# Diagonals of B ahead of the split, a second product for chunk 2, the norm's diagonal on ScalarE, and other load orders in the head

## The chip, the cores and the metric

The kernel runs on the 8 cores of one Trainium2 chip. Every core has its own 4 images (64 tokens) and reads all the weights; the cores don't talk to each other. The time is that of the slowest core on the device, in microseconds. Engines are written as in the profile: PE is TensorE, PEld its weight loads, DVE VectorE, ACT ScalarE, POOL GpSimd, SP SyncE.

## What is computed

Patches of 16x16x3 are projected to 192 numbers per token; then come four layers of a Mamba block with a norm after it, then a norm over the sum with the tokens, a mixture of 8 experts with the best two per token, and a last norm.

```python
h = _L0_tok_ref(x, L0_tok_W, L0_tok_b)          # patches @ W.T + b
for l in range(4):                              # _L0_attn_ref
    xin, z = split(x @ inw[l].T)                # 192 -> 2 x 384
    xc = silu(causal_conv4(xin) + convb)
    dt, Bs, Cs = split(xc @ xpw[l].T)           # 12, 16, 16
    dt = softplus(dt @ dtw[l].T + dtb)
    dA = exp(dt * A);  dBu = (dt * xc) * Bs     # 384 x 16 states
    h_t = dA_t * h_{t-1} + dBu_t;  y_t = h_t . C_t
    y = (y + xc * Dp) * silu(z)
    x = layernorm(y @ outw[l].T) * g[l] + b[l] + x
h = layernorm(h + x)
h = layernorm(h + moe(h))                       # router, top 2 of 8, gelu
```

## The kernel before

Each engine has one program written out by hand, and semaphores order them; there is no scheduler, so the order on an engine is the order in the code. Within a layer the work goes like this, with the names that matter here.

PE multiplies `xT` by `in_w` (`in_proj_conv`, `in_proj_gate`, L361). DVE and ACT do the convolution and Silu, three chunks of 128 channels, to `xc`. `x_proj` (L384) multiplies the three chunks by `xpw_sb` into `psB` bank 1: rows 0 to 11 are the low-rank part of dt, rows 32 to 127 three copies of B and C. DVE's `x_proj_out` copies out of it `dtlow` (L810), all rows to `BCf` (L811), and, from `b_tokens` on PE (L400), `BT` (L813). `dt_proj` (L393) makes the argument of softplus in `psX2`. The softplus is a sum on PE of `xabs` (L407), `lnw` (L410) and `rest` (L412) with the identity as weights; ACT makes `xabs`, `zexp` and `lnw` (L672 to L676), DVE makes `wm1` and `rest` (L818, L820), and DVE reads the sum to `dt` (L822) and multiplies `u = dt * xc` (L916).

POOL meanwhile does `split_parts` (L1021 to L1029: five instructions that cut `BCf` into three bf16 parts in `BCs`) and then `diag_B` (L1036: `BT` times the identity into `Bd`, 64 x 512). PE's `B_rows` and `C_rows` (L439) spread `BCs`, and `outer` (L433) multiplies the transposed `u` (`uT`, copied by ACT at L696 after two units of decay) by `Bd`. Then DVE scans, POOL and DVE multiply by C, PE adds (`y_sum`, L466), DVE gates, and PE's `out_proj` (L478) follows.

The norm: DVE's statistics to `mv` (L864), on ACT `norm_scale` (Ln at L714 to `lnv`, Exp at L716 to `rstd`), on DVE `cent` (L879) and `rdiag`, the diagonal of `rstd` (L884), and on PE `norm_out` (L503), which multiplies `cent` by `rdiag` and adds it to the residual in the same bank.

`keep_busy(n)` (L517) is n products of zeros, 512 columns each, with no use for the result; they fill PE's waits. `BUSY` gives n by place.

The head: SP issues the loads of `tok_w` in halves, then `in_w` of layer 0 in halves; ACT's queue issues the patches in halves, `eye`, `tok_b` and the small ones. Waits on the progress of DVE's memsets (`pads_set`, `dA_zero`, L889 to L898) put them apart in time. All loads of SP share one queue, those of ACT another.

Of the kernel before, what the change touches and what calls it, by code (L numbers as in the profile page):

```python
# [6 lines left out]

# [5 lines left out]
LAYERS = 4  # L15
# [61 lines left out]

BUSY = dict(tok=8, tok_half=3, tok_T=1, in_first=2, x_proj=0, abs=2, softplus=1, uT=2, norm=4, in_proj=1, hT=15, logits=4)

# [4 lines left out]
def tower_program(nc, patches, tok_w, tok_b, in_w, xp_w, dt_w, out_w, lngb, gtok, smalls, a_log,  # L84
# [8 lines left out]
    with ctx:  # L93
# [6 lines left out]
        def sem(name):  # L100
            return ctx.enter_context(nc.semaphore(name))
# [143 lines left out]
        ld_in = [sem(f"ld_in{l}") for l in range(LAYERS)]  # L245
        ld_gate, ld_xp = sem("ld_gate"), sem("ld_xp")
        ld_pat = [sem(f"ld_pat{half}") for half in range(2)]
        ld_lay = [sem(f"ld_lay{l}") for l in range(LAYERS)]
# [8 lines left out]
        xc_done, z_done, xd_done = sem("xc_done"), sem("z_done"), sem("xd_done")  # L257
        dtlow_done, bc_mm, bcf_done = sem("dtlow_done"), sem("bc_mm"), sem("bcf_done")
        bc_hi, rem_done, bc_mid, rem2_done, bc_lo = (sem("bc_hi"), sem("rem_done"), sem("bc_mid"),
# [23 lines left out]
        dsum_done, y2_mm, fin_done, out_done = sem("dsum_done"), sem("y2_mm"), sem("fin_done"), sem("out_done")  # L283
        MISC = 4
        LDLAY, LDFFN, LDEXP = 16 * 3, 16 * 7, 16 * 10
# [6 lines left out]
        with nc.Block() as block:  # L292

            @block.sync
            def _(sp):
                sp.dma_start(tokw_sb[:, 0:PC // 2, :], tok_w[:, 0:PC // 2, :]).then_inc(ld_tok[0], 16)
                sp.wait_ge(pads_set, 3)
                sp.dma_start(tokw_sb[:, PC // 2:PC, :], tok_w[:, PC // 2:PC, :]).then_inc(ld_tok[1], 16)
                sp.wait_ge(dA_zero, 2)
                sp.dma_start(inw_sb[:, 0, :, 0:DI], in_w[0][:, :, 0:DI]).then_inc(ld_in[0], 16)  # L300
                sp.wait_ge(ld_tok[0], 16)
                sp.dma_start(inw_sb[:, 0, :, DI:2 * DI], in_w[0][:, :, DI:2 * DI]).then_inc(ld_gate, 16)
# [39 lines left out]
            def _(pe):  # L342
                def tok():

                    for half in range(2):
                        if half == 1:
                            keep_busy(BUSY["tok_half"])
                        pe.wait_ge(ld_pat[half], 16)
                        pe.wait_ge(ld_tok[half], 16)
                        for j in range(half * PC // 2, (half + 1) * PC // 2):  # L350
                            mm = pe.matmul(tok_out, pat_sb[:, j, :], tokw_sb[:, j, :], start=(j == 0), stop=(j == PC - 1))
                    mm.then_inc(tok_mm, 1)
                    pe.wait_ge(ld_eye, 16)
# [26 lines left out]
                def x_proj(l):  # L380

                    for c in range(C):
                        pe.wait_ge(xc_done, C * l + c + 1)
                        mm = pe.matmul(psB[:, 1, 0:PAD], xpw_sb[:, l, c, :], xc[:, c, :],  # L384
                                       start=(c == 0), stop=(c == C - 1))
                    mm.then_inc(bc_mm, 1)
                    b_tokens(l)
                    dt_proj(l)

                def dt_proj(l):  # L390
# [255 lines left out]
            def _(act):  # L646
# [57 lines left out]
                def gain_copy(l):  # L704
# [3 lines left out]
                    act.activation(gain_sb[:, :], psO[0:NTOK, 0:D], ACT.Copy).then_inc(gain_done, 1)  # L708

                def norm_scale(s):  # L710

                    act.wait_ge(mv_done, s + 1)
                    act.wait_ge(misc_set, MISC)
                    act.activation(lnv[:, :], mv[:, 1:2], ACT.Ln, bias=eps_col[0:NTOK, :]).then_inc(lnv_done, 1)  # L714
                    act.wait_ge(lnv_done, s + 1)
                    act.activation(rstd[:, :], lnv[:, :], ACT.Exp, scale=-0.5).then_inc(rstd_done, 1)  # L716


                act.dma_start(pat_sb[:, 0:PC // 2, :], patches[:, 0:PC // 2, :]).then_inc(ld_pat[0], 16)
                act.preload_act_table_set("silu_and_others")  # L720
                act.wait_ge(pads_set, 3)
                act.dma_start(pat_sb[:, PC // 2:PC, :], patches[:, PC // 2:PC, :]).then_inc(ld_pat[1], 16)
                act.dma_start(ident[:, :], eye).then_inc(ld_eye, 16)
                act.dma_start(tokb_sb[:, :], tok_b).then_inc(ld_tokb, 16)
                act.wait_ge(ld_tok[0], 16)
                act.dma_start(sm_sb[:, :, :, :], smalls).then_inc(ld_sm, 16)
# [3 lines left out]
                for k in range(2):  # L730
                    act.wait_ge(tokT_mm, k + 1)
                    act.activation(xT[:, 0, k, 0:NTOK], nT[k], ACT.Identity,
                                   bias=tokb_sb[:, k:k + 1]).then_inc(xT_done, 1)
                act.wait_ge(dA_zero, 3)
                for l in range(LAYERS):
                    for c in CONV_ACT:
                        conv_last_tap(l, c)
                    silus(l)
                    softplus(l)
                    if l == 0:  # L740
                        decay_rates()
                    for step, i in ACT_ORDER:
                        dict(D=decay, K=C_copy, V=u_copy)[step](l, i)
                    if l < LAYERS - 1:
                        gain_copy(l)
                    norm_scale(l)
                    if l < LAYERS - 1:
                        act.preload_act_table_set("silu_and_others")
# [37 lines left out]
            def _(dve):  # L786
# [21 lines left out]
                def x_proj_out(l):  # L808
                    dve.wait_ge(bc_mm, l + 1)
                    dve.tensor_scalar(dtlow[0:RANK, 0:NTOK], psB[0:RANK, 1, 0:NTOK], 0.5, None, ALU.mult).then_inc(dtlow_done, 1)  # L810
                    dve.tensor_copy(BCf[:, :], psB[:, 1, 0:NTOK]).then_inc(bcf_done, 1)  # L811
                    dve.wait_ge(bT_mm, l + 1)
                    dve.tensor_copy(BT[:, :], bT_out).then_inc(BT_done, 1)  # L813

                def softplus_out(l):
# [50 lines left out]
                def normalize(s, dst, src, done):  # L866
                    dve.wait_ge(rstd_done, s + 1)
                    dve.wait_ge(mv_done, s + 1)
                    dve.tensor_scalar(dst, src, mv[:, 0:1], rstd[:, :], ALU.subtract,
                                      ALU.mult).then_inc(done, 1)  # L870
# [11 lines left out]
                def scale_out(l):  # L882
                    dve.wait_ge(rstd_done, l + 1)
                    dve.tensor_scalar(rdiag[:, :], ident[0:NTOK, 0:NTOK], rstd[:, :], None, ALU.mult).then_inc(rdiag_done, 1)  # L884
                    for k in range(2):
                        dve.wait_ge(nT_mm, 2 * l + k + 1)
                        dve.tensor_copy(xT[:, l + 1, k, 0:NTOK], nT[k]).then_inc(xT_done, 1)  # L887
# [6 lines left out]
                dve.memset(dtlow[0:32, :], 0.5).then_inc(pads_set, 1)  # L894
                for third in range(3):
                    dve.memset(dA[:, third * NST * CT // 3:(third + 1) * NST * CT // 3], 0.0).then_inc(dA_zero, 1)
                dve.memset(eps_col[:, :], EPS).then_inc(misc_set, 1)
                dve.memset(hpad[NTOK:2 * NTOK, :], 0.0).then_inc(misc_set, 1)  # L898
                dve.wait_ge(tok_mm, 1)
                for k in range(2):  # L900
                    half = slice(k * DK, (k + 1) * DK)
                    dve.tensor_copy(xt0[:, half], tok_out[:, half]).then_inc(xt0_done, 1)
                dve.wait_ge(ld_eye, 16)
                for o in range(2):
                    dve.tensor_copy(ident2[o * NTOK:(o + 1) * NTOK, :],
                                    ident[o * NTOK:(o + 1) * NTOK, o * NTOK:(o + 1) * NTOK]).then_inc(misc_set, 1)
# [22 lines left out]
                dve.wait_ge(cent_done, LAYERS)  # L929
                dve.wait_ge(rstd_done, LAYERS)  # L930
                dve.wait_ge(res_mm, 1)
# [84 lines left out]
            def _(pool):  # L1016
# [136 lines left out]
```

## Time and profile before

| | us |
|---|---|
| median of 3 runs | 138.58 (138.44 to 139.91) |
| the profiled execution | 138.36 |
| its span, slowest core | 136.6 |
| span of all cores | 134.8 to 136.6 |

| engine | busy us | share | instructions |
|---|---|---|---|
| PE | 121.9 | 89% | 871 |
| PEld | 87.4 | 64% | 871 |
| DVE | 86.6 | 63% | 215 |
| ACT | 66.7 | 49% | 199 |
| POOL | 56.2 | 41% | 85 |

The span runs from the first to the last instruction of a core. The profiler takes one execution; the time of an execution is a little longer than its span. Line numbers (L412) are those of the kernel before. A matmul in fp32 appears as two entries, x2 is one product. The time of a timeline's entry is that of the merged group, from its first start to its last end, and the ends of matmuls are modelled, so neighbours on PE overlap. "Idle before" says what ended the wait of the engine.

### The profile page before, as it was taken

To read this page: it belongs to the slowest core of one execution; us is meant where nothing else is said; L and a number is where in the kernel's file an instruction comes from. 1 tells how busy PE (TensorE), PEld (TensorE's weight loads), DVE (VectorE), ACT (ScalarE), POOL (GpSimd) and SP (SyncE) were. 2 spreads that over 40 slices of the span, in tenths; PEclk is the share of its full clock that TensorE was granted. 3 is DMA by queue.
4 is the path that set the end of the run, shared out by engine and by line. 5 is a ranking of instruction groups with operands and counts; after the bars stand their busy time and mean duration, and the time that the engine had idled before them with its cause. 6 is when DMAs were issued, how large, how long until landed. Compare 5 with 4: busy or idle time off the path is not lost.

```text
span 136.6 us, 2559 instructions; the slowest of 8 cores (134.8 to 136.6 us)
## 1 busy us (share of the span) xinstructions
PE 121.9 (89%) x871; PEld 87.4 (64%) x871; DVE 86.6 (63%) x215; ACT 66.7 (49%) x199; POOL 56.2 (41%) x85
## 2 busy tenths in 40 slices
PE   7987987998998799899879989987999999999960
PEld 2437756894875689577568957855985444456740
DVE  6525379984636999454699935459993658826121
ACT  3013759821673983167398406739840244606201
POOL 7001559960145997014599702359980000000000
PEclk9999999999999999999999999999999999999998
DMA  3782898000039499999999999600000000000000
GB/s 110 165 175 82 240 281 216 2 2 0 0 115 223 123 216 197 313 292 278 279 281 281 270 257 266 179 19 0 5 0 0 0 5 0 0 0 0 5 0 14
DMA packets 8212, 16.70 MB, mean 122 GB/s; under 512 B 1964, under 2 KB 4584, under 8 KB 8200
## 3 DMA queue, kind: packets, MB, share of 16 engines
q1 hardware_dynamic: 7256, 16.22, 46.2%
q10 hardware_dynamic: 944, 0.32, 1.2%
q8 instruction: 7, 0.11, 0.3%
q14 instruction: 5, 0.04, 0.1%
HBM read 16.49 MB, written 0.05 MB: 121 GB/s over the span
## 4 chain that ended last, share of the span: by engine, by line
PE 68%; DVE 13%; ACT 9%; DMA 5%; issue 3%; DVEq 0%
PE psY L466 17%; PE psY L608 6%; DMA inw_sb<-in_in_w_dram 5%; PE psX L433 5%; PE psZ L361 4%; PE psO L478 3%; ACT dA L685 3%; DVE rest L820 3%; PE psC L361 3%; PE psB L384 3%; PE psB L433 3%; PE psX L393 3%; PE psC L588 2%; PE psB L588 2%; PE psZ L433 2%
## 5 line engine op out<-in xcount | busy, mean ns | idle before, releaser
L466 PE MATMUL psY<-hs,ident 128*128 128x192 f32 x128 | 24.2, 338 | 0.1
L1053 POOL TENSOR_TENSOR hs<-hs,Cb 128x384 f32<-128x384 f32 x24 | 23.3, 996 | 0.0
L466 PEld LDWEIGHTS psY<-hs,ident 128*128 128x128 f32 x128 | 20.3, 189 | 2.2 <-DVE hs L851 0.7
L685 ACT ACTIVATE dA<-dt,na_sb 128x60 f32<-128x60 f32 x72 | 17.8, 330 | 7.7 <-DVE dt L822 7.7
L1044 POOL TENSOR_TENSOR dtA<-dt,na_sb 128x384 f32<-128x384 f32 x20 | 16.8, 863 | 5.3 <-DVE dt L822 5.3
L517 PE MATMUL psY<-zeros 128*128 128x512 bf16 x60 | 18.1, 414 | 1.0 <-DVE zeros L889 1.0
L714 ACT ACTIVATE lnv<-mv,eps_col 64x1 f32<-64x1 f32 x6 | 1.8, 294 | 27.6 <-DVE mv L864 27.6
L842 DVE TENSOR_TENSOR_SCAN hs<-dA,psX 128x384 f32<-128x384 f32 x12 | 11.2, 936 | 0.5
L842 DVE TENSOR_TENSOR_SCAN hs<-dA,psZ 128x384 f32<-128x384 f32 x12 | 11.3, 942 | 0.4
L691 ACT ACTIVATE dA<-dtA 128x360 f32<-128x360 f32 x20 | 9.5, 497 | 2.5 <-POOL dtA L1044 2.3
L517 PEld LDWEIGHTS psY<-zeros 128*128 128x128 bf16 x60 | 5.8, 105 | 6.5 <-issue 2.5
L1062 POOL TENSOR_TENSOR xTb<-xT,lngb_sb 96x128 f32<-96x128 f32 x4 | 1.6, 395 | 17.4 <-DVE xT L887 17.4
L608 PE MATMUL psY<-wo_sb,hs 128*64 128x192 f32 x96 | 8.5, 329 | 0.0
L842 DVE TENSOR_TENSOR_SCAN hs<-dA,psB 128x384 f32<-128x384 f32 x8 | 7.5, 940 | 0.1
L608 PEld LDWEIGHTS psY<-wo_sb,hs 128*64 128x64 f32 x96 | 6.6, 137 | 1.3 <-issue 0.5
L759 ACT ACTIVATE dA<-hb 128x384 f32<-128x384 f32 x8 | 4.1, 522 | 6.9 <-DVE hb L950 6.6
L433 PE MATMUL psX<-Bd,uT 128*128 128x128 f32 x48 | 7.0, 281 | 0.0
L1070 POOL TENSOR_TENSOR xd<-xc,sm_sb 128x192 f32<-128x192 f32 x4 | 2.0, 511 | 11.4 <-ACT xc L658 11.4
L433 PE MATMUL psB<-Bd,uT 128*128 128x128 f32 x24 | 3.7, 291 | 3.3 <-ACT uT L696 2.4
L433 PEld LDWEIGHTS psX<-Bd,uT 128*128 128x128 f32 x48 | 6.0, 191 | 1.0 <-issue 1.0
L478 PE MATMUL psO<-outw_sb,yg 128*64 128x192 f32 x24 | 4.7, 331 | 1.5 <-DVE yg L859 1.5
L361 PE MATMUL psZ<-xT,inw_sb 96*128 96x128 f32 x48 | 6.0, 275 | 0.0
(167 smaller groups left out, 228.7 us busy)
## 6 DMA issues: line engine op xcount, KB each, us to landing
wo_sb<-in_wo_dram SPq DMA_DIRECT2D x8, 576.0 KB, 15.9
wia_sb<-in_wi_dram SPq DMA_DIRECT2D x8, 288.0 KB, 14.3
inw_sb<-in_in_w_dram SPq DMA_DIRECT2D x3, 576.0 KB, 6.6
bi_sb<-in_bi_dram SPq DMA_DIRECT2D x2, 768.0 KB
wib_sb<-in_wi_dram SPq DMA_DIRECT2D x16, 96.0 KB, 13.9
outw_sb<-in_out_w_dram SPq DMA_DIRECT2D x4, 288.0 KB, 4.2
xpw_sb<-in_xp_w_dram SPq DMA_DIRECT2D x4, 192.0 KB
wia_sb<-in_wi_dram SPq DMA_DIRECT2D x8, 96.0 KB, 14.4
```

What stands on the lines that cost most here:

```text
L361: return pe.matmul(dst, inw_sb[:, l % 2, k, e * 128:(e + 1) * 128], xT[:, l, k, :], start=(k == 0), stop=(k == 1))
L433: mm = pe.matmul(by_state(dBu(i), i)[:, c, :, :], uT[:, c, :], Bd[:, n0:n0 + NU[i], :], start=True, stop=True)
L466: mm = pe.matmul(y_in, ident[:, :], by_state(unit(hs, i), i)[:, :, n, :], start=False, stop=last, skip_group_check=True)
L478: mm = pe.matmul(psO[0:NTOK, 0:D], yg[:, c, :], outw_sb[:, l, c, :], start=(c == 0), stop=(c == C - 1))
L517: pe.matmul(bank[:, :], zeros[:, :], zeros[:, 0:1].to_broadcast([128, 512]), start=True, stop=True)
L588: mm = pe.matmul(up_bank[p % 2][half][o * NTOK:(o + 1) * NTOK, 0:HALF], hT[:, 0, 0:NTOK], wia_sb[:, 2 * p + o, half * HALF:(half + 1) * HA ...
L608: mm = pe.matmul(down[o * NTOK:(o + 1) * NTOK, :], hgT[:, p % 2, f, o * NTOK:(o + 1) * NTOK], wo_sb[:, 2 * p + o, f, :], start=(p == 0 and ...
L685: a = act.activation(seqs(by_state(unit(dA, i), i)[:, c, n, :])[:, :, 1:T], seqs(dt[:, c, :])[:, :, 1:T], ACT.Exp, scale=na_sb[:, l, c, U0 ...
L691: act.activation(seqs(unit(dA, i))[:, :, 1:T], seqs(unit(dtA, i))[:, :, 1:T], ACT.Exp).then_inc(dA_done, 1)
L842: dve.tensor_tensor_scan(unit(hs, i), unit(dA, i), dBu(i), 0.0, ALU.mult, ALU.add).then_inc(scan_done, 1)
L1044: pool.tensor_tensor(by_state(unit(dtA, i), i), dt[:, :, :].unsqueeze(2).to_broadcast([128, C, n, NTOK]), na_sb[:, l, :, n0:n0 + n].unsque ...
L1053: pool.tensor_tensor(by_state(unit(hs, i), i), by_state(unit(hs, i), i), Cb[:, m0:m0 + n, :].unsqueeze(1).to_broadcast([128, C, n, NTOK]), ...
```

## The change

Three things are changed.

In every layer `x_proj` multiplies chunk 2 first by only 32 columns of weights (a new semaphore `low_mm` releases `dtlow`), and by all 128 after `dt_proj`; the second product adds again to rows 0 to 31, which nobody reads any more. DVE copies `BT` before `BCf`, and POOL does `diag_B` before `split_parts`.

In the norms behind layers 0 to 2 ACT's second Exp writes `rdiag` directly: its input is `dmask`, -0.5 on the diagonal and -200 off it, its scale is `lnv` and its bias half the logarithm of `VAR_SCALE`. DVE's `rdiag` product goes, and `keep_busy` there has 3 products instead of 4.

In the head SP issues both halves of `tok_w` at once, ACT the patches in one load with `eye` and `tok_b` behind it; `dA` is cleared in two halves instead of three thirds, and `in_w` goes out behind the first; the gate half of `in_w` and the small loads wait for the patches. PE begins with 12 `keep_busy` products instead of 8, and the 3 between the halves of the token product go.

```diff
-BUSY = dict(tok=8, tok_half=3, tok_T=1, ... norm=4, ...)
+BUSY = dict(tok=12, tok_T=1, ... norm=3, ...)
...
             def _(sp):
-                sp.dma_start(tokw_sb[:, 0:PC // 2, :], tok_w[:, 0:PC // 2, :]).then_inc(ld_tok[0], 16)
-                sp.wait_ge(pads_set, 3)
-                sp.dma_start(tokw_sb[:, PC // 2:PC, :], tok_w[:, PC // 2:PC, :]).then_inc(ld_tok[1], 16)
-                sp.wait_ge(dA_zero, 2)
+                for half in range(2):
+                    js = slice(half * PC // 2, (half + 1) * PC // 2)
+                    sp.dma_start(tokw_sb[:, js, :], tok_w[:, js, :]).then_inc(ld_tok[half], 16)
+                sp.wait_ge(dA_zero, 1)
                 sp.dma_start(inw_sb[:, 0, :, 0:DI], in_w[0][:, :, 0:DI]).then_inc(ld_in[0], 16)
-                sp.wait_ge(ld_tok[0], 16)
+                sp.wait_ge(ld_pat, 16)
                 sp.dma_start(inw_sb[:, 0, :, DI:2 * DI], in_w[0][:, :, DI:2 * DI]).then_inc(ld_gate, 16)
...
                     for half in range(2):
-                        if half == 1:
-                            keep_busy(BUSY["tok_half"])
-                        pe.wait_ge(ld_pat[half], 16)
+                        if half == 0:
+                            pe.wait_ge(ld_pat, 16)
                         pe.wait_ge(ld_tok[half], 16)
...
                 def x_proj(l):
-                    for c in range(C):
+                    for c in range(C - 1):
                         pe.wait_ge(xc_done, C * l + c + 1)
-                        mm = pe.matmul(psB[:, 1, 0:PAD], xpw_sb[:, l, c, :], xc[:, c, :],
-                                       start=(c == 0), stop=(c == C - 1))
-                    mm.then_inc(bc_mm, 1)
+                        pe.matmul(psB[:, 1, 0:PAD], xpw_sb[:, l, c, :], xc[:, c, :], start=(c == 0), stop=False,
+                                  skip_group_check=True)
+                    pe.wait_ge(xc_done, C * (l + 1))
+                    pe.matmul(psB[0:32, 1, 0:PAD], xpw_sb[:, l, C - 1, 0:32], xc[:, C - 1, :], start=False, stop=True,
+                              skip_group_check=True).then_inc(low_mm, 1)
                     b_tokens(l)
                     dt_proj(l)
+                    pe.matmul(psB[:, 1, 0:PAD], xpw_sb[:, l, C - 1, :], xc[:, C - 1, :], start=False, stop=True,
+                              skip_group_check=True).then_inc(bc_mm, 1)
...
+                def norm_diag(l):
+                    act.wait_ge(mv_done, l + 1)
+                    act.wait_ge(misc_set, MISC)
+                    act.activation(lnv[:, :], mv[:, 1:2], ACT.Ln, scale=VAR_SCALE, bias=veps_col[:, :]).then_inc(lnv_done, 1)
+                    act.wait_ge(lnv_done, l + 1)
+                    act.activation(rdiag[:, :], dmask[:, :], ACT.Exp, scale=lnv[:, :], bias=root_col[:, :]).then_inc(rdiag_done, 1)
...
-                act.dma_start(pat_sb[:, 0:PC // 2, :], patches[:, 0:PC // 2, :]).then_inc(ld_pat[0], 16)
-                act.preload_act_table_set("silu_and_others")
-                act.wait_ge(pads_set, 3)
-                act.dma_start(pat_sb[:, PC // 2:PC, :], patches[:, PC // 2:PC, :]).then_inc(ld_pat[1], 16)
+                act.dma_start(pat_sb[:, :, :], patches).then_inc(ld_pat, 16)
                 act.dma_start(ident[:, :], eye).then_inc(ld_eye, 16)
                 act.dma_start(tokb_sb[:, :], tok_b).then_inc(ld_tokb, 16)
-                act.wait_ge(ld_tok[0], 16)
+                act.preload_act_table_set("silu_and_others")
+                act.wait_ge(ld_pat, 16)
                 act.dma_start(sm_sb[:, :, :, :], smalls).then_inc(ld_sm, 16)
...
-                    norm_scale(l)
-                    if l < LAYERS - 1:
+                    if l == LAYERS - 1:
+                        norm_scale(l)
+                    else:
+                        norm_diag(l)
                         act.preload_act_table_set("silu_and_others")
...
                 def x_proj_out(l):
-                    dve.wait_ge(bc_mm, l + 1)
+                    dve.wait_ge(low_mm, l + 1)
                     dve.tensor_scalar(dtlow[0:RANK, 0:NTOK], psB[0:RANK, 1, 0:NTOK], 0.5, None, ALU.mult).then_inc(dtlow_done, 1)
-                    dve.tensor_copy(BCf[:, :], psB[:, 1, 0:NTOK]).then_inc(bcf_done, 1)
                     dve.wait_ge(bT_mm, l + 1)
                     dve.tensor_copy(BT[:, :], bT_out).then_inc(BT_done, 1)
+                    dve.wait_ge(bc_mm, l + 1)
+                    dve.tensor_copy(BCf[:, :], psB[:, 1, 0:NTOK]).then_inc(bcf_done, 1)
...
                 def scale_out(l):
-                    dve.wait_ge(rstd_done, l + 1)
-                    dve.tensor_scalar(rdiag[:, :], ident[0:NTOK, 0:NTOK], rstd[:, :], None, ALU.mult).then_inc(rdiag_done, 1)
...
-                for third in range(3):
-                    dve.memset(dA[:, third * NST * CT // 3:(third + 1) * NST * CT // 3], 0.0).then_inc(dA_zero, 1)
+                for half in range(2):
+                    dve.memset(dA[:, half * NST * CT // 2:(half + 1) * NST * CT // 2], 0.0).then_inc(dA_zero, 1)
                 dve.memset(eps_col[:, :], EPS).then_inc(misc_set, 1)
+                dve.memset(veps_col[:, :], VAR_SCALE * EPS).then_inc(misc_set, 1)
+                dve.memset(root_col[:, :], 0.5 * math.log(VAR_SCALE)).then_inc(misc_set, 1)
...
                 dve.wait_ge(ld_eye, 16)
+                dve.tensor_scalar(dmask[:, :], ident[0:NTOK, 0:NTOK], -0.5 - OFF_DIAGONAL, OFF_DIAGONAL, ALU.mult,
+                                  ALU.add).then_inc(misc_set, 1)
...
                     skip_term(l)
+                    diag_B(l)
                     split_parts(l)
-                    diag_B(l)
```

## Rows read from the trace of the kernel before

**Rows 1.** Head of the page (span) and TensorE's granted clock in 40 slices.

```profile
span 136.6 us, 2559 instructions; the slowest of 8 cores (134.8 to 136.6 us)
...
PEclk9999999999999999999999999999999999999998
```

**Rows 2.** Timeline of PE: start us, us, engine, line, operation, count [idle before <-releaser].

```profile
18.54 0.59 PE L412 MATMUL psX<-rest,ident 128*128 128x192 f32 x2 [0.42 <-DVE rest L820]
...
39.52 0.94 PE L393 MATMUL psX<-dtlow,dtw_sb 128*128 128x128 f32 x6
40.29 0.60 PE L517 MATMUL psY<-zeros 128*128 128x512 bf16 x2
40.87 0.59 PE L407 MATMUL psX<-xabs,ident 128*128 128x192 f32 x2
...
41.66 0.59 PE L410 MATMUL psX<-lnw,ident 128*128 128x192 f32 x2
42.68 0.59 PE L412 MATMUL psX<-rest,ident 128*128 128x192 f32 x2 [0.42 <-DVE rest L820]
...
46.04 0.94 PE L433 MATMUL psB<-Bd,uT 128*128 128x128 f32 x6 [0.81 <-ACT uT L696]
```

**Rows 3.** Timeline of ACT, DVE and PE at the norm behind layer 0.

```profile
33.82 0.20 ACT L716 ACTIVATE rstd<-lnv 64x1 f32<-64x1 f32 x1
...
34.06 0.25 DVE L884 TENSOR_SCALAR rdiag<-ident,rstd 64x64 f32<-64x64 f32 x1
...
34.45 0.35 PE L503 MATMUL psZ<-rdiag,cent 64*96 64x64 f32 x2 [0.24 <-DVE rdiag L884]
```

**Rows 4.** Timeline of DVE in layer 1.

```profile
39.32 0.20 DVE L811 COPY BCf<-psB 128x64 f32<-128x64 f32 x1
...
41.54 1.08 DVE L820 TENSOR_TENSOR rest<-zexp,wm 128x192 f32<-128x192 f32 x1
...
43.69 0.36 DVE L916 TENSOR_TENSOR u<-dt,xc 128x192 f32<-128x192 f32 x1
```

**Rows 5.** Timeline of POOL in layer 1.

```profile
39.59 0.24 POOL L1021 CAST BCs<-BCf 128x64 bf16<-128x64 f32 x1 [0.40 <-DVE BCf L811]
...
41.27 1.13 POOL L1036 TENSOR_TENSOR Bd<-ident,BT 64x512 f32<-64x512 f32 x1
43.74 3.37 POOL L1044 TENSOR_TENSOR dtA<-dt,na_sb 128x384 f32<-128x384 f32 x4 [1.33 <-DVE dt L822]
```

**Rows 6.** Instructions of L384: count, ns min/median/max, first and last start, shape.

```profile
L384 PEld LDWEIGHTS psB<-xc,xpw_sb x24: 186/189/192, 13.6 to 87.0; 128*128 128x128 f32 x24
```

**Rows 7.** Timeline of ACT in layer 1.

```profile
41.25 0.36 ACT L676 ACTIVATE lnw<-zexp 128x192 f32<-128x192 f32 x1
```

**Rows 8.** Instructions of L651 and L658, ns min/median/max.

```profile
L651 ACT ACTIVATE acc<-psC,sm_sb x4: 404/404/405, 12.2 to 84.6; 128x64 f32<-128x64 f32 x4
...
L658 ACT ACTIVATE xc<-acc x12: 256/256/258, 13.2 to 86.6; 128x64 f32<-128x64 f32 x12
```

**Rows 9.** Chain of waits of the slowest core: start us, us, what.

```profile
4.25 6.68 DMA inw_sb<-in_in_w_dram
```

**Rows 10.** Timeline of DVE and PE in the head.

```profile
2.23 0.91 DVE L896 MEMSET dA<- 128x1024 f32 x1 [0.16 <-issue]
...
1.00 3.59 PE L517 MATMUL psY<-zeros 128*128 128x512 bf16 x8 [1.00 <-DVE zeros L889]
```

**Rows 11.** Half a microsecond of the head: length, engines' busy time, PEclk, DMA share, GB/s.

```profile
3.50:4.00 0.50, 0.50 (x3) 0.15 (x1) 0.50 (x1) 0.00 (x0) 0.00 (x0) 1.00 0.18 28
```

**Rows 12.** Chain of waits of core 1.

```profile
8.13 1.19 PE psO L351 x6
...
10.62 0.98 PE psC L361 x8
```

**Rows 13.** The two halves of `tok_w`, slowest core.

```profile
DMA to landing us min/median/max: 3.3/4.1/4.9
```

**Rows 14.** `smalls`, core 2.

```profile
DMA to landing us min/median/max: 5.1/5.1/5.1
```

More of the change, by code:

```diff
@@ L10 @@
+import math
 import concourse.bass as bass
@@ L30 @@
 A_LOG_MAX = 80.0
+VAR_SCALE = 2e5
+OFF_DIAGONAL = -200.0
 E = 8
@@ L75 @@
 CONV_ACT = [c for c in range(C) if c not in CONV_DVE]
-BUSY = dict(tok=8, tok_half=3, tok_T=1, in_first=2, x_proj=0, abs=2, softplus=1, uT=2, norm=4, in_proj=1, hT=15, logits=4)
+BUSY = dict(tok=12, tok_T=1, in_first=2, x_proj=0, abs=2, softplus=1, uT=2, norm=3, in_proj=1, hT=15, logits=4)
 SM_CONVW, SM_CONVB, SM_DP = 0, 4, 5
@@ L134, in tower_program @@
         eps_col = sb("eps_col", [128, 1])
+        veps_col = sb("veps_col", [NTOK, 1])
+        root_col = sb("root_col", [NTOK, 1])
+        dmask = sb("dmask", [NTOK, NTOK])
         xT = sb("xT", [DK, LAYERS, 2, PAD])
@@ L245, in tower_program @@
         ld_in = [sem(f"ld_in{l}") for l in range(LAYERS)]
-        ld_gate, ld_xp = sem("ld_gate"), sem("ld_xp")
-        ld_pat = [sem(f"ld_pat{half}") for half in range(2)]
+        ld_gate, ld_xp, ld_pat = sem("ld_gate"), sem("ld_xp"), sem("ld_pat")
         ld_lay = [sem(f"ld_lay{l}") for l in range(LAYERS)]
@@ L257, in tower_program @@
         xc_done, z_done, xd_done = sem("xc_done"), sem("z_done"), sem("xd_done")
-        dtlow_done, bc_mm, bcf_done = sem("dtlow_done"), sem("bc_mm"), sem("bcf_done")
+        low_mm, dtlow_done, bc_mm, bcf_done = sem("low_mm"), sem("dtlow_done"), sem("bc_mm"), sem("bcf_done")
         bc_hi, rem_done, bc_mid, rem2_done, bc_lo = (sem("bc_hi"), sem("rem_done"), sem("bc_mid"),
@@ L283, in tower_program @@
         dsum_done, y2_mm, fin_done, out_done = sem("dsum_done"), sem("y2_mm"), sem("fin_done"), sem("out_done")
-        MISC = 4
+        MISC = 7
         LDLAY, LDFFN, LDEXP = 16 * 3, 16 * 7, 16 * 10
@@ L733, in _ @@
                                    bias=tokb_sb[:, k:k + 1]).then_inc(xT_done, 1)
-                act.wait_ge(dA_zero, 3)
+                act.wait_ge(dA_zero, 2)
                 for l in range(LAYERS):
@@ L866, in normalize @@
                 def normalize(s, dst, src, done):
-                    dve.wait_ge(rstd_done, s + 1)
+                    dve.wait_ge(rstd_done, s - LAYERS + 2)
                     dve.wait_ge(mv_done, s + 1)
@@ L929, in _ @@
                 dve.wait_ge(cent_done, LAYERS)
-                dve.wait_ge(rstd_done, LAYERS)
+                dve.wait_ge(rstd_done, 1)
                 dve.wait_ge(res_mm, 1)
```

## The prediction, made before the change was run

> **What bounds the kernel now.** I read the head of the page first. The slowest core's span is 136.6 us, the others lie down to 134.8, and TensorE's granted clock is at full level in nearly every slice [rows 1]. The profiled execution took 138.36 us, so 1.76 us lie around the span; the median of the runs shown is 138.58, 0.22 more. Then the chain of waits over the whole span: it is a head of 10.93 us, four layers of 24.1 us each (L412 of the first two starts at 18.54 and 42.68 [rows 2]), and the experts. It is mostly PE work in order, so I looked for the places where PE stands still on it, with the timelines engine by engine. In a layer there are three: between the softplus sums (0.42 us on `rest` [rows 2]), before the outer products (0.81 us on `uT` [rows 2]), and at the norm [rows 3]. All layers repeat these pieces within 0.05 us, so I read layer 1 and multiply.
>
> The reader should see one oddity. `rest` is a DVE tensor_tensor of 128x192 with two SBUF sources and takes 1.08 us; `u` is the same form and takes 0.36 [rows 4]. `rest` begins at 41.54 while POOL is inside `Bd` (41.27 for 1.13, so to 42.40) and ends at 42.62, 0.22 after `Bd` [rows 4, 5]. It does so in all four layers. So `rest` is held up by POOL's `Bd`, costs 0.72 us more than it needs, and PE's L412 waits for it.
>
> **The port in the skill.** This row says that DVE stood still under one POOL instruction. The Trainium skill, SBUF — State Buffer, Who interferes with whom, states that a DVE instruction with two SBUF inputs and a GpSimd instruction that reads SBUF exclude each other for one whole instruction, whichever comes first. By that rule `rest` can be held by one instruction of the split, not by five; the trace of before agrees for one instruction and has no case of several in a row.
>
> **Change 1: `diag_B` ahead of the split, chunk 2 in two parts.** New order, in layer 1's old times.
> The 32-column product takes the place of the 128-column one before `dtlow`. Moving columns stay the same, only two weight loads of 189 ns [rows 6] get smaller. Bounds are nothing and about 0.1 us; I take 0.05.
> `BT` needs no `BCf` copy ahead of it now and is done by about 39.75, so `Bd` runs from 39.8 to 40.95 (1.13 [rows 5]), when DVE has no work with two SBUF sources.
> The full product of chunk 2 comes after `dt_proj`: two passes. The six passes of L393 plus what follows start 39.52 to 40.29, so 0.13 to 0.15 us a pass and 0.3 for two [rows 2]. They start at 40.25, end their issue at 40.55 and are drained by about 40.7. The `BCf` copy (0.20 [rows 4]) ends at 40.9, well before DVE is wanted for `wm1` at about 41.2.
> The split then starts on POOL at 41.0, directly behind `Bd`. It took 39.59 to 41.27 = 1.68 us with its handovers [rows 5], so it ends by 42.7, or 42.85 if it lets `rest` in once. `rest` wants to start at 41.49; if the split's subtraction holds the port (0.3 us, about 41.3 to 41.6), it ends at 41.85 to 41.9. That is 0.7 us earlier than 42.62.
> Now PE is late next, because the two passes lie ahead of its softplus work. From 40.55: two keep_busy at 0.22 each (0.60 for two that overlap [rows 2], and half of the head's 0.43 a start, below) to 40.98; the sum of `xabs`, 0.43 (its 0.59 less the 0.16 by which the end modelled for it overlaps the next entry), to 41.41; one keep_busy, 0.22 and a little, to 41.66; `lnw` is ready then (old end 41.61 [rows 7], 0.05 earlier now); its sum, 0.43, to 42.1. So L412 starts at 42.1 instead of 42.68: 0.58 us. If the drain of L393 (to 40.46) has to be counted as well, it is 42.25 and 0.43 us; if PE hides the two passes fully, `rest` bounds, at 41.95, and it is 0.73. I take 0.55 per layer, **2.2 us** for four, bounds 1.7 and 2.9.
> Who waits for the moved split: `B_rows`, which starts behind L412's issue, at 42.68 + 0.43 = 43.11, now. It will be wanted at 42.55 and get its input at 42.75 to 42.9, so PE waits 0.2 to 0.35. Covered: with 24 small products behind it, `u_transposes` starts by about 43.8 and ends by 44.3, while the outer products wait for `uT`, which ACT copies only after seven decay instructions (PE idles 0.81 us up to 46.04 [rows 2]); shifted by 0.55 that is still 1.2 us behind the transposes. Without that cover each 0.1 us of split would cost 0.1. `dtA` on POOL starts at 43.74 with `dt` [rows 5], so at 43.2 now, behind the end of the split at 42.85: no loss, 0.3 us of room.
>
> **Change 2: the diagonal of the norm on ACT.** Now: `rstd` at 33.82, `rdiag` on DVE 34.06 to 34.31, PE at 34.45 [rows 3]. The second Exp now writes `rdiag` itself, 64x64 with a scale and a bias from columns. That form is not in the trace. Nearest: 0.256 us for 64 columns without such operands, 0.404 for 64 columns with both, from PSUM [rows 8]. It is nearest to the second, 0.40. Then `rdiag` is ready at 34.22 instead of 34.31: 0.1 us, bounds 0.05 and 0.24, three times: **0.3 us**. keep_busy loses one of four, 0.22 us, so PE is free before 34.1. The table load behind it starts 0.2 later and has more than 0.8 us of room before the next layer's convolution. The last layer and both later norms keep the old form.
>
> **Change 3: the head.** The slowest core waits for `in_w`: issued 4.25 behind two thirds of the `dA` memset, 6.68 us to landing at 10.93 [rows 9]. A third takes 0.91 us from 2.23 [rows 10]; a half takes 1.36, so the issue comes at 3.65, 0.6 earlier. The second halves of the token loads no longer wait for the small memsets that end ahead of 2.23 and go out at about 1.1 and 0.75. The DMA engines were only 18% busy from 3.5 to 4.0 us [rows 11]; that hole of 0.4 us is filled. Since they are near 90% busy afterwards, the bytes ahead of `in_w` set its landing: between 0.4 (the hole) and 0.9 us earlier, so 10.0 to 10.5.
> On PE: eight keep_busy take 3.59 [rows 10], 0.43 a start, the 1.2 GHz level, though the clock row gives full level there too [rows 1]; twelve end at about 6.1, or 5.8 if the clock rises among them. Core 1 started its last six token passes at 8.13, when late patches landed, and in_proj at 10.62, 2.49 later [rows 12]. With six more passes (1.12) in_proj is 3.6 us behind the token start: 9.7. The first loads land 3.3 to 4.9 us after issue [rows 13], so at 4 to 6; with all at once I expect the last by 6. So `in_w` still ends last in the slowest core, at about 10.3: **0.7 us**, bounds 0 and 1.3.
> The small loads (`smalls`, `lngb`, `sel`) go out behind the whole of the patches, near 5.6, where they went behind the first half of `tok_w`. In core 2 `smalls` took 5.1 us to land [rows 14], so 10.7; the convolution wants it behind the first products of in_proj, some tenths after 10.3. I take nothing, but by little room: a later landing is part of the head's lower bound.
> The small memsets and `dmask` lie on DVE while it waits for the token product or for in_proj: nothing.
>
> **Sum.** 2.2 + 0.3 + 0.7 = 3.2 us. 138.36 - 3.2 = 135.2 for an execution like the profiled one; from the median, 138.58 - 3.2 = **135.4 us**.
>
> **Rivals.**
> *Only half arrives (0.15).* Either PE counts the drain and more between the sums, so the layers give 0.3 each (1.2 us), or the head gives nothing because `in_w` is late anyway. 1.2 + 0.3 + 0.3 = 1.8: 136.8 us. For it: 90% busy DMA engines in the head, and PE becomes the bound between the sums. Against: the 0.42 us idle of PE before L412 holds the two passes.
> *POOL does not let DVE in (0.08).* The five instructions of the split follow each other within 0.1 us. If `rest` waits for all, it ends at 42.7 + 0.22 = 42.9, L412 starts at 42.95: +0.27 a layer, +1.1 in all, less 0.3 and 0.7: 138.7 us, no change. For it: the trace has no case of a gap that DVE used. Against: each instruction of the split waits for a semaphore of the one before, so the port is free in between. The quoted rule speaks against it as well.
> *The clock falls (0.05), the slower side.* With one keep_busy less at each norm and a new wait at `B_rows`, PE falls to its 1.2 GHz level. A keep_busy start costs 0.43 there and 0.22 at 2.4 GHz, so work takes twice its time. If each fall lasts as long as the eight starts of the head, 3.6 us, it costs 1.8; the second fall turns the 3.2 us of gain into a loss, and one at each of the three changed norms gives 135.4 + 5.4 = 140.8 us. Against: the new gaps are 0.1 us longer at the norm and 0.35 at `B_rows`, both below the 0.81 us behind which the products of today keep their short durations [rows 2].
>
> *More than that (0.02).* PE hides the two passes fully and `in_w` lands in time: 2.9 + 0.3 + 1.3 = 4.5, so 134.1 us or below.
>
> **Numbers.** My forecast, 135.4, has 0.70, own range 134.3 to 136.4 (layers 1.7 to 2.9, head 0.2 to 1.1). To leave out no more than two in ten, the range takes in the half case: 134.2 to 137.3. About 1% is what a measurement of this kernel can tell from no change. Faster by over 1% (under 137.2): 0.70 + 0.02 + most of the half case = 0.84. Within 1%: the port rival and the rest of the half case, 0.11. Slower: 0.05.
>
> **What would show it.** `rest` at 0.35 to 0.45 us, starting with `wm1`'s end, and L412 following L410 with no idle; `Bd` before the split on POOL; a layer of 23.45 us instead of 24.1; ACT's `rdiag` at 0.40 and PE's norm product 0.1 earlier; in_proj of layer 0 at 9.7 to 10.5 in all cores. Wrong if `rest` stays above 0.7, if `dtA` or `uT` ends its idle later than I say, if `smalls` ends a wait of DVE, or if the clock row shows less than 0.9 in a layer.

## The result, and the profile after

The changed kernel takes 134.36 us in the median (133.99 to 134.74, 4 runs) against 138.51 for the kernel before in the same measurement. The ratio is 0.968, 95% interval 0.962 to 0.974: 4.2 to 4.4 us less, where 3.2 were forecast. Some executions of every kernel run in a slower state, with a lower granted clock in one or more cores; the ratios leave these out, the medians don't. A second measurement, on the chip of the last three experiments, gives 134.12 us and 0.970 (0.966 to 0.974).

The page of the changed kernel, its head and the granted clock:

```profile
span 132.7 us, 2564 instructions; the slowest of 8 cores (131.0 to 132.7 us)
...
PEclk9999999999999999999999999999999999999997
```

136.6 us have become 132.7 [rows 1], and the clock row is as before but for its last slice. The chain of waits through layer 1, from the narrow product of chunk 2 to `dt`:

```profile
37.21 0.41 PE psB L392 x2
37.61 0.45 PE psO L409 x6
38.06 0.86 PE psX L402 x6
38.92 0.22 PE psB L396 x2
39.15 0.43 PE psY L526 x2
39.58 0.35 PE psX L416 x2
39.93 0.22 PE psY L526
40.15 0.57 PE psX L419 x2
40.72 0.34 PE psX L421 x2
41.09 0.36 DVE dt L840
```

Between `dt_proj` (L402) and `dt` the chain now runs over PE alone, without ACT or DVE; before it went over `xabs`, `zexp`, `wm1` and `rest`. In-order PE work that is back to back looks like the bound; an experiment below shows that it isn't. The timelines of the same stretch, PE first, then DVE, then POOL:

```profile
37.99 0.94 PE L402 MATMUL psX<-dtlow,dtw_sb 128*128 128x128 f32 x6
...
39.42 0.52 PE L416 MATMUL psX<-xabs,ident 128*128 128x192 f32 x2
...
40.13 0.59 PE L419 MATMUL psX<-lnw,ident 128*128 128x192 f32 x2
40.56 0.49 PE L421 MATMUL psX<-rest,ident 128*128 128x192 f32 x2
41.21 0.41 PE L448 MATMUL psB<-BCs,selb 128*128 128x64 bf16 x8 [0.16 <-POOL BCs L1049]
...
43.82 0.94 PE L442 MATMUL psB<-Bd,uT 128*128 128x128 f32 x6 [0.80 <-ACT uT L705]
```

```profile
39.18 0.23 DVE L831 COPY BCf<-psB 128x64 f32<-128x64 f32 x1 [0.93 <-PE psB L396]
39.72 0.26 DVE L836 TENSOR_SCALAR wm<-zexp 128x192 f32<-128x192 f32 x1 [0.31 <-ACT zexp L683]
40.01 0.36 DVE L838 TENSOR_TENSOR rest<-zexp,wm 128x192 f32<-128x192 f32 x1
```

```profile
38.33 1.04 POOL L1056 TENSOR_TENSOR Bd<-ident,BT 64x512 f32<-64x512 f32 x1 [0.59 <-DVE BT L829]
39.47 0.24 POOL L1041 CAST BCs<-BCf 128x64 bf16<-128x64 f32 x1
...
40.92 0.23 POOL L1049 CAST BCs<-rem 32x64 bf16<-32x64 f32 x1
```

`rest` takes 0.36 us instead of 1.08 [rows 4]. `Bd` runs from 38.33 to 39.37, when DVE has nothing to do with two SBUF sources, and the split from 39.47 to 41.15. L421, the sum of `rest`, starts 0.43 us behind L419 with no idle; before there was 0.42 of it [rows 2]. `B_rows` waits 0.16 us for the split, and the outer products still wait 0.80 us for `uT`: the cover is there.

The norm (ACT, then PE):

```profile
32.10 0.29 ACT L723 ACTIVATE lnv<-mv,veps_col 64x1 f32<-64x1 f32 x1 [5.20 <-DVE mv L882]
32.42 0.44 ACT L725 ACTIVATE rdiag<-dmask,root_col,lnv 64x64 f32<-64x64 f32 x1
...
33.01 0.35 PE L512 MATMUL psZ<-rdiag,cent 64*96 64x64 f32 x2 [0.41 <-ACT rdiag L725]
```

`rdiag` takes 0.44 us, 0.04 more than the nearest row [rows 8], so the norm product starts 0.91 us behind the start of `lnv` (32.10), where it was 0.95 (33.50 to 34.45 [rows 3]).

The head, chain of the slowest core, and the landing of the two halves of layer 0's `in_w` in the same core:

```profile
1.21 6.77 DMA tokw_sb<-in_tok_w_dram
...
10.52 0.98 PE psC L366 x8
```

```profile
DMA to landing us min/median/max: 5.0/5.2/5.4
```

A half of `tok_w` ends last there, not `in_w` [rows 9]: issued at 1.21 it lands 6.77 us later, and in_proj starts at 10.52, behind the token product. `in_w` is issued at 3.71 and lands by 9.1.

Where the 3.86 us between the two profiled executions' chains lie:

| stretch | before | after | gained |
|---|---|---|---|
| start to in_proj of layer 0 | 10.97 | 10.52 | 0.45 |
| layer 0 | 24.33 | 23.33 | 1.00 |
| layer 1 | 24.12 | 23.30 | 0.82 |
| layer 2 | 24.12 | 23.30 | 0.82 |
| layer 3 to its out_proj | 20.43 | 19.66 | 0.77 |
| out_proj to the last instruction | 29.81 | 29.81 | 0.00 |

The before and after columns are each one execution, its slowest core. In layer 0, 0.18 of the 1.00 belong to the head: the first eight in_proj passes take 0.98 us behind a full queue and took 1.16 behind the wait for `in_w`. So the head gave 0.63, the norms 3 x 0.04 = 0.12, and change 1 some 0.78 in each layer, 3.1 in all.

### The profile page after: what moved, and what is told of

The parts are those of the page before. It is cut to its first block, busy times and chain, and to the rows that moved or that the text cites. A ratio compares the mean times of both kernels' runs of the same rounds, so it can differ in the third digit from the quotient of the medians.

```text
span 132.7 us, 2564 instructions; the slowest of 8 cores (131.0 to 132.7 us)
## 1 busy us (share of the span) xinstructions
PE 119.1 (90%) x877; PEld 86.8 (65%) x877; DVE 83.4 (63%) x214; ACT 67.4 (51%) x199; POOL 55.9 (42%) x85
## 4 chain that ended last, share of the span: by engine, by line
PE 76%; ACT 8%; DVE 6%; DMA 5%; issue 2%; SPq 0%; DVEq 0%
PE psY L475 18%; PE psY L617 6%; DMA tokw_sb<-in_tok_w_dram 5%; PE psX L442 5%; PE psY L526 4%; PE psZ L366 4%; PE psO L487 4%; ACT dA L694 3%; PE psC L366 3%; PE psB L442 3%; PE psX L402 3%; PE psC L597 2%; PE psB L597 2%; PE psZ L442 2%; PE psX L419 2%
## 5 line engine op out<-in xcount | busy, mean ns | idle before, releaser
L526 PE MATMUL psY<-zeros 128*128 128x512 bf16 x58 | 17.6, 417 | 1.0 <-DVE zeros L905 1.0
L723 ACT ACTIVATE lnv<-mv,veps_col 64x1 f32<-64x1 f32 x3 | 0.9, 294 | 15.6 <-DVE mv L882 15.6
L731 ACT ACTIVATE lnv<-mv,eps_col 64x1 f32<-64x1 f32 x3 | 0.9, 294 | 12.1 <-DVE mv L882 12.1
```

The costliest lines, as they stand in the source:

```text
L526: pe.matmul(bank[:, :], zeros[:, :], zeros[:, 0:1].to_broadcast([128, 512]), start=True, stop=True)
```

## The experiments

All ratios are against the kernel before, measured beside each group of experiments on the same chip. "A layer" is layer 1, from in_proj to in_proj in the chain of waits; it is 24.12 us before.

| kernel | ratio (95%) | a layer |
|---|---|---|
| e_swap | 0.980 (0.975 to 0.985) | 23.47 |
| e_chain | 0.978 (0.974 to 0.982) | 23.34 |
| e_norm | 1.002 (0.998 to 1.005) | 24.08 |
| e_head | 0.996 (0.993 to 0.999) | 24.15 |
| e_bd_halves | 0.988 (0.980 to 0.996) | 23.71 |
| e_twopart | 0.994 (0.989 to 0.998) | 23.94 |
| e_abs0 | 0.964 (0.959 to 0.968) | 23.31 |
| e_abs4 | 0.972 (0.967 to 0.977) | 23.46 |
| e_after_again | 0.970 (0.966 to 0.974) | 23.31 |
| e_gate_late | 0.973 (0.969 to 0.977) | |
| e_inw_pat | 0.980 (0.973 to 0.986) | |
| e_tok8 | 0.981 (0.976 to 0.986) | |

**The two lines of POOL alone.** Kernel before, and:

```diff
-                    split_parts(l)
                     diag_B(l)
+                    split_parts(l)
```

> The kernel before with one edit: POOL does diag_B ahead of split_parts; x_proj stays in one part, head and norm stay. Theory A (the port: `rest` waits for the whole of Bd, and nothing else of change 1 matters much): `rest` falls from 1.08 to about 0.36 us, the layer from 24.12 to about 23.4 us, -2.8 us in all. It lacks what the narrow product of chunk 2 gives (0.1 a layer as measured between L392 and L402 of the changed kernel). Rival B (the gain needs the two-part product, since the split otherwise lies elsewhere or PE is bound): less than -1.5 us. Rival C (DVE gets no gap inside the split): `rest` stays above 0.7 us.

DVE, then POOL, in layer 1 of this kernel:

```profile
41.46 0.33 DVE L818 TENSOR_SCALAR wm<-zexp 128x192 f32<-128x192 f32 x1 [1.46 <-ACT zexp L674]
41.82 0.36 DVE L820 TENSOR_TENSOR rest<-zexp,wm 128x192 f32<-128x192 f32 x1
```

```profile
40.07 1.03 POOL L1036 TENSOR_TENSOR Bd<-ident,BT 64x512 f32<-64x512 f32 x1 [0.67 <-DVE BT L813]
...
41.37 0.31 POOL L1023 TENSOR_TENSOR rem<-BCf,BCs 128x64 f32<-128x64 f32 x1
```

`rest` is down to 0.36 us, and the layer by 0.65 of the 0.82 us. Theory A holds; two lines carry most of the change. 2.0% of 138.5 is 2.8 us, as expected.

**The whole of change 1.** The edit is the part of the diff on `x_proj`, `x_proj_out` and the order on POOL.

> The kernel before with the whole of change 1 (diag_B ahead of the split, chunk 2 in two parts, BT before BCf), norm and head as before. Theory A: `rest` 0.36 us, a layer of 23.34 us (the changed kernel's 23.30 and 0.04 for the norm), -3.1 to -3.3 us. If the two-part product is worth its 0.1 a layer, it is 0.3 to 0.4 us below the kernel with the swap alone; if the two extra passes cost PE time ahead of L412, it is equal or slower than that.

The layer is 0.13 us shorter than with the swap alone, so 0.5 us in four; the two ratios overlap, and only the chain tells them apart. The narrow product brings 0.08 of it: in the changed kernel L402 starts 0.85 us behind the start of the narrow product, 37.21 to 38.06 on the chain, where the full one needed 0.93 (38.66 to 39.59). Most of the rest lies between the last sum and `dt`, 0.57 us in e_swap and 0.53 here; with the swap alone `wm1` takes 0.33 us instead of 0.26, and `rest` ends 0.07 later behind the start of `lnw`.

**The norm alone.** The part of the diff on `norm_diag`, `dmask`, `scale_out` and norm=3.

> The kernel before with change 2 alone (rdiag written by ACT, 3 keep_busy at the norm). By the two traces mv to the norm product goes from 0.95 to 0.91 us: -0.12 us in all, no change that can be measured. Rival (the prediction's own size): 0.1 a layer, -0.3 us. Rival 2: the shorter keep_busy lets the clock fall, then slower by 1 us or more.

A layer of 24.08 us, 0.04 less, and no change in time that can be measured. The clock did not fall.

**The head alone.** The part of the diff on the loads, the memset of `dA` and tok=12.

> The kernel before with change 3 alone (load orders, memset in halves, 12 keep_busy). in_proj of layer 0 starts 0.6 us earlier in the mean of the cores, and 0.3 to 0.7 earlier in the slowest: -0.4 to -0.9 us. Rival: the slowest core's loads are as late as before, 0. In the trace the slowest core waits for a half of tok_w and no longer for in_w.

In_proj of layer 0 starts at 9.86 us in the slowest core, 1.1 earlier than in the profile of before, but the time is only 0.4% shorter. Part of it is given back in layer 0, which takes 24.55 to 24.57 us in the eight cores, 0.4 more than layer 1. The timeline of DVE there:

```profile
26.86 0.54 DVE L830 TENSOR_TENSOR psZ<-u,psB 128x384 f32<-128x384 f32 x1
27.91 0.95 DVE L840 TENSOR_TENSOR_SCAN hs<-dA,psZ 128x384 f32<-128x384 f32 x1 [0.51 <-DVE psZ L830]
```

Between the product that ends at 27.40 and the scan at 27.91 DVE stands still for 0.5 us, although its inputs are there; in the kernels before and after that gap is 0.1. What it waited for is not shown.

**Bd in two instructions, at its old place.**

```diff
-                    pool.tensor_tensor(Bd[0:NTOK, :, :], ...).then_inc(Bd_done, 1)
+                    m = NB_PE // 2
+                    for h in range(2):
+                        pool.tensor_tensor(Bd[0:NTOK, h * m:(h + 1) * m, :], ...).then_inc(Bd_done, 1)
```

> The kernel before, order unchanged (split first), but Bd written by two POOL instructions of 64x256 instead of one of 64x512, back to back with no wait between them. Theory A (one POOL instruction holds the port, and DVE gets it in the next gap): `rest` waits for the first half only and takes about 0.55 us instead of 1.08; L412 starts about 0.56 us earlier in a layer, the layer is 0.6 us shorter, -2.4 us in all, nearly the gain of the swap. Rival C (POOL keeps the port while it has work queued): `rest` stays at 1.08 to 1.15 us and the time stays within 0.3 us of before.

`rest` in layer 1, and all halves of `Bd`:

```profile
41.34 0.65 DVE L820 TENSOR_TENSOR rest<-zexp,wm 128x192 f32<-128x192 f32 x1
```

```profile
L1038 POOL TENSOR_TENSOR Bd<-ident,BT x8: 707/714/722, 17.3 to 89.2; 64x256 f32<-64x256 f32 x8
```

`rest` takes 0.65 us instead of 1.08: it gets the port after the first half, though POOL has the second one ready behind it with no wait between them. This speaks directly against the rival by which POOL keeps DVE out as long as it has work. The gain is 0.41 us a layer, and not 0.6, since each half takes 0.71 us where half of the whole's 1.13 is 0.57: `rest` waits for a dearer half. What makes the halves dear was not tried; `wm1`, which runs when the first starts, and `rest`, which waits when the second does, may each hold POOL up.

**Two parts without the swap.** Change 1 with `split_parts` still ahead of `diag_B`.

> The kernel before with chunk 2 in two parts and BT before BCf, but POOL still does the split ahead of Bd. Theory A: the split comes 1.4 us later and `rest` meets its short instructions instead of Bd, so `rest` is short (0.36 to 0.45 us) and dt is 0.7 us earlier; but Bd then lies behind the split at 42.7 to 43.8 (layer 1's times), POOL reaches dtA about 1.2 us after dt, the second decay unit and uT on ACT come late, and the gain is given back: a layer within 0.3 us of 24.12, in all -1.2 to +1.5 us. Rival: if the two-part product were what brings the gain, a layer of 23.3 to 23.5 us.

DVE, then POOL:

```profile
40.94 0.36 DVE L825 TENSOR_TENSOR rest<-zexp,wm 128x192 f32<-128x192 f32 x1
42.01 0.35 DVE L827 SCALAR_TENSOR_TENSOR dt<-zexp,psX 128x192 f32<-128x192 f32 x1 [0.72 <-PE psX L416]
42.40 1.09 DVE L921 TENSOR_TENSOR u<-dt,xc 128x192 f32<-128x192 f32 x1
```

```profile
42.15 1.04 POOL L1041 TENSOR_TENSOR Bd<-ident,BT 64x512 f32<-64x512 f32 x1
43.15 3.39 POOL L1049 TENSOR_TENSOR dtA<-dt,na_sb 128x384 f32<-128x384 f32 x4
```

`rest` is short, as expected, but `u` now takes 1.09 us: it starts at 42.40 with two SBUF sources while `Bd` runs from 42.15 to 43.19. The stall has moved from `rest` to `u`, and the layer is 0.18 us shorter, not 0.8. I had expected the late `dtA` (43.15, 0.75 behind the start of the decay on ACT) to give the gain back and had not seen that `u` would meet the port; both do it. So neither the two-part product nor a short `rest` is the point, but that `Bd` lies where DVE has no work with two SBUF sources.

**No fill, and twice the fill, ahead of the sum of `xabs`.** The changed kernel with `abs=0` and with `abs=4` in place of `abs=2`.

> The changed kernel without the two keep_busy products ahead of the sum of `xabs`; 0.43 us of PE work is gone there in every layer. The prediction's theory (between dt_proj and L421 PE's own work is the bound, so the two extra passes cost their time): L421 starts 0.2 to 0.4 us earlier, the layer is 0.2 to 0.4 us shorter, -0.8 to -1.6 us against the changed kernel. Theory Q (ACT's chain xabs, zexp, lnw sets the start of L419, PE's fill is hidden behind it): L419 starts at the same distance from L402, within 0.03 us, no change against the changed kernel (134.4), unless the clock falls.

> The changed kernel with four keep_busy products instead of two ahead of the sum of `xabs`; 0.43 us more PE work in every layer. The prediction's theory: all of it is paid, +1.7 us against the changed kernel. Theory Q: PE has 0.1 to 0.15 us of slack before lnw is ready, so 0.3 us a layer is paid, +1.2 us.

PE in layer 1 with 0, then with 4:

```profile
39.10 0.59 PE L416 MATMUL psX<-xabs,ident 128*128 128x192 f32 x2 [0.20 <-ACT xabs L681]
...
39.89 0.59 PE L419 MATMUL psX<-lnw,ident 128*128 128x192 f32 x2
40.32 0.49 PE L421 MATMUL psX<-rest,ident 128*128 128x192 f32 x2
```

```profile
39.86 0.49 PE L416 MATMUL psX<-xabs,ident 128*128 128x192 f32 x2
...
40.40 0.49 PE L419 MATMUL psX<-lnw,ident 128*128 128x192 f32 x2
40.72 0.49 PE L421 MATMUL psX<-rest,ident 128*128 128x192 f32 x2
```

With none, L416 waits for `xabs` and everything from L419 on stands at the distance that it has in the changed kernel: `dt` starts 7.24 us behind in_proj in both, a layer is 23.31 and 23.30. The chain named PE only because the modelled end of PE's fill (40.15) lies 0.07 us behind the end of ACT's `lnw` (40.08). Theory Q holds. With four, `dt` is 0.16 us later, half of what theory Q said and less than half of the other theory's 0.43. The reason is in the spacing: queued one behind the other the sums start 0.32 us apart (40.40 to 40.72), where a sum that had to wait for its input keeps the next off by 0.43 (39.89 to 40.32 with none). So PE had more room than the rows of before show, in which each of these sums stood behind a wait: with 0.43 us of work more, L419 starts only 0.27 later (40.40 behind in_proj at 33.85, where it is 40.13 behind the same 33.85 in the changed kernel), so 0.16 us were free.

**The head's loads.** The changed kernel, measured again beside three others:

> The changed kernel as it is, on the chip of the three runs beside it: 3.0 to 3.3% below the kernel before. In its slowest core a half of tok_w, not in_w, ends the wait ahead of in_proj.

In this execution too the slowest core's wait for a half of `tok_w` ends ahead of in_proj, which starts at 10.28.

```diff
-                sp.wait_ge(ld_pat, 16)
+                sp.wait_ge(ld_tok[1], 16)
                 sp.dma_start(inw_sb[:, 0, :, DI:2 * DI], ...).then_inc(ld_gate, 16)
```

> The changed kernel with the gate half of in_w issued behind the second half of tok_w instead of behind the patches. Theory H (in the slowest core the late half of tok_w lands late because in_w's halves share the DMA engines with it): the second half of tok_w lands 0.3 to 0.8 us earlier in the slowest core, in_proj starts up to 0.5 us earlier there, 0 to -0.5 us. Rival: its lateness is not from the gate half, and the loads behind (xp_w, a_log) come later: 0 to +0.5 us.

The chain of core 2:

```profile
1.21 6.08 DMA tokw_sb<-in_tok_w_dram
...
7.31 4.36 DMA inw_sb<-in_in_w_dram
...
11.71 1.60 PE psZ L366 x12
```

The second half of `tok_w` lands 6.1 to 6.6 us after its issue in the latest cores, where it took 5.8 to 6.8: no change, so the gate half is not what makes it late. The gate half, issued at 7.31, now ends last at 11.67, when the gate's products want it. The time, 134.60 us, is 0.5 us above the changed kernel measured beside it, as the rival had it, and the two intervals overlap.

> The changed kernel with the first half of in_w issued behind the patches' landing (about 5 us) instead of at 3.7, and its gate half behind the second half of tok_w. Theory H: both halves of tok_w have the DMA engines for themselves and land by 6.3 us in every core; but in_w has 4.5 to 6 us to landing, so it ends last at 9.8 to 11: between -0.3 and +0.6 us. Rival: the landing of tok_w does not change, then +0.3 us or more.

By the ratio it is 1.0% above the changed kernel, 1.4 us, at the rival's end. The four executions behind the ratio spread from 134.58 to 136.54 us, and the intervals still touch (0.973 and 0.974). The median of all six is 136.29. The chain of core 6 in the profiled execution, at 136.88 us the longest of the six:

```profile
6.67 5.69 DMA inw_sb<-in_in_w_dram
12.40 1.61 PE psZ L366 x12
```

In five of the eight cores the gate products wait for the late gate half, here until 12.40, where the slowest core of the changed kernel starts them at 11.95. In core 3, the slowest, in_proj itself waits for the first half, which lands at 11.24. So `in_w` is better issued early; how much of the 1.4 us these waits make is not shown. The latest `tok_w` half lands at 7.3 us, not by 6.3 as theory H wanted, though 6.1 us behind its issue where it was 6.8 and 6.5 in the changed kernel's two profiled executions. Whether the first half of `in_w` delays it a little stays open, as this is one execution.

> The changed kernel with 8 keep_busy products instead of 12 at the start. In the profile the token product began right behind the twelfth in cores 0, 1, 3, 6 and 7, at 5.4 to 6.3 us. Theory: in these cores it begins 0.5 to 1 us earlier, but partly at the 1.2 GHz level (0.37 us a pass instead of 0.19); the slowest core waits for its loads anyway, so the time moves by less than 0.3 us. Rival: PE idles while it waits for the loads, the clock stays low longer, and the time is 0.5 us or more longer.

135.64 us, 1.1% above. The rival wins. Token product of core 5, then of core 2, then its second half in the slowest core, 0, with that core's row from 9 to 10 us (PEclk is the third number from the end) and the clock row of its page:

```profile
5.58 4.05 PE L356 MATMUL psO<-tokw_sb,pat_sb 128*64 128x192 f32 x12 [0.98 <-DMA tokw_sb<-in_tok_w_dram]
```

```profile
4.61 2.24 PE L356 MATMUL psO<-tokw_sb,pat_sb 128*64 128x192 f32 x12
```

```profile
7.87 2.03 PE L356 MATMUL psO<-tokw_sb,pat_sb 128*64 128x192 f32 x6 [1.44 <-DMA tokw_sb<-in_tok_w_dram]
```

```profile
9.00:10.00 1.00, 1.00 (x4) 0.34 (x2) 0.06 (x1) 0.00 (x0) 0.00 (x0) 0.50 0.80 113
```

```profile
PEclk9977999999999999999999999999999999999999
```

In core 5 PE stood idle for 0.98 us ahead of the loads, and the twelve token passes take 4.05 us where core 2, with no such idle, needs 2.24. In core 0 PE stood idle for 0.67 and 1.44 us, and the last six passes take 2.03, 0.34 each, while the granted clock is 0.50, the 1.2 GHz level. Core 5's passes take the same 0.34 us, though its row reads 1.00. In the profile of the changed kernel the passes stay at 0.19 to 0.21 us in every core, also behind a wait of 0.86 us (core 5), and in e_after_again behind one of 1.21 (core 7). So the four extra products keep the passes short. The wait alone doesn't decide it: with eight, core 7 waits 1.16 us and its twelve passes take 2.14, while core 6 doesn't wait and takes 3.01. What sorts these two is not shown.

## Why the prediction was right or wrong

**Read rightly.** `rest` is held for the whole of `Bd` and comes free when `Bd` moves: shown from three sides (e_swap, e_bd_halves, e_twopart). The forecast `rest` of 0.35 to 0.45 us is 0.36. Its start and that of `Bd` and the split are within 0.1 us of the old times I gave them. `B_rows` waits 0.16 (0.2 to 0.35 said) under the cover of `uT`. The port rival, the fall of the clock and the late small loads did not come.

**The step that failed** is in change 1: "Now PE is late next, because the two passes lie ahead of its softplus work", and the term built on it, 0.55 us per layer, 2.2 for four, bounds 1.7 and 2.9. Measured are 0.78 a layer, 3.1, beyond the upper bound. PE is not late: ACT's `lnw` sets the start of L419. e_abs0 takes 0.43 us of PE work away and L419 doesn't move; e_abs4 shows 0.16 us of room, where the prediction has PE arrive at 41.66, 0.10 behind `lnw`. What stood is that L421 follows L419 by 0.43 us with no idle. Three terms make the difference of 0.23, to 0.01. First, 0.09: L421 starts at 40.56, which is 42.01 in old time (in_proj of the two layers lies 1.45 apart), not 42.1, because L419 waits for `lnw` alone, and the narrow product brings `lnw` forward by 0.08, of which I took 0.05. Second, 0.10 that I did not have at all: a sum that follows another at once is done sooner, from L412 to `dt` it was 0.63 us (42.68 to 43.31), from L421 to `dt` it is 0.53 (40.56 to 41.09). I added the old 0.63 in silence by moving `dt` as far as L412. Third, 0.03 by which I went below my own count, 0.58, for fear that the drain of L393 and the two passes would be paid. They are not: from L402 to L416 it is 1.43 us (37.99 to 39.42) where it was 1.35 (39.52 to 40.87 [rows 2]), and even these 0.08 don't reach L419. My lower bound was that fear, and my upper bound, `rest` alone, left the second term out.

**The norm** was mis-sized: 0.3 us was 0.12. The form costs 0.44, not 0.40, and a DVE instruction less saves little when an ACT instruction grows by 0.24.

**The head** gave 0.63 of the 0.7, but not as written. "So `in_w` still ends last in the slowest core" failed: issued 0.54 us earlier it lands at 9.1, not at 10.3, and the second half of `tok_w` or PE's fill is last in every core. The token loads do not land by 6 in all cores: the last one lands between 5.5 and 8.0 us. Two errors cancel, so it is luck that 0.63 is near 0.7. In_proj starts at 8.8 to 10.5 us in the eight cores, where 9.7 to 10.5 were said; in the slowest core of e_after_again it is 10.28, so this start moves by 0.2 us from one execution to the next.

**The sum.** 3.1 + 0.12 + 0.63 = 3.85 us, the 3.86 of the chains. Against the median shown before the change, 138.58, the ratio gives 134.17, just under the lower end of the range, 134.2; the centre, 135.4, was 1.2 us too high. 0.65 of that is in the chains (3.85 against 3.2), 0.9 too little for change 1 and 0.25 too much for the other two; the rest lies between one profiled execution and the median of several. The single parts measured alone give 2.25% + 0.39% - 0.16% = 2.5%, less than the 3.0 to 3.2% of the whole; the intervals overlap, and the 0.4 us that layer 0 lost in e_head accounts for some of it.

## What to carry to other kernels

Look for one instruction form with two durations: the same tensor_tensor at 0.36 and at 1.08 us pointed at the port, and moving one POOL instruction to a place where DVE does nothing with two SBUF sources was worth 2%. Before moving it, walk through every DVE instruction with two SBUF sources in the new place; e_twopart shows the stall jump to the next one. And where the chain of waits runs through filler products, it names the filler: take the filler away, in thought or in a run, before pricing work beside it.

## What the runs showed that I had not expected

A `tensor_scalar` with one SBUF source seems to take part in the exclusion as well. `wm1`, 192 columns, takes 0.26 us, but 0.33 in e_swap, where it starts 0.09 behind a POOL subtraction; and `Bd` takes 1.13 us when it starts 0.02 behind `wm1` [rows 5] and 1.04 when DVE stands still. `wm1` of before, in layer 1:

```profile
41.25 0.26 DVE L818 TENSOR_SCALAR wm<-zexp 128x192 f32<-128x192 f32 x1 [1.46 <-ACT zexp L674]
```

The same goes for the subtraction of the split that starts 0.07 behind `wm1` in the changed kernel: 0.35 us, where it took 0.30 before. It isn't so for every instruction with one SBUF source: in e_twopart `Bd` starts 0.14 us behind `dt`, a scalar_tensor_tensor that reads `zexp` from SBUF and the sum from PSUM, and both keep their times, 1.04 and 0.35 us. These are durations side by side; no run varied the form of `wm1`. The Trainium skill, SBUF — State Buffer, Who interferes with whom, names tensor_scalar among the operations that can take the shared pair in their two-port modes; the durations of `wm1` and `Bd` agree with it, and which mode the instruction ran in no run here shows.

Eight fill products at the start instead of twelve cost 1.1%, with a token product at up to 0.34 instead of 0.19 us a pass in three of the five cores that waited for their loads. And an fp32 sum of 192 columns follows its neighbour after 0.32 us when both are queued, after 0.43 when the first had to wait.
